# FP4 stages: the gated products' codes scaled in two halves, and ScalarE's anchor placed ahead of both SiLU halves

## The chip, the cores and the metric

The kernel runs on one core of a Trainium2 chip. The metric is the device time of one execution in microseconds (us); less is better. The engines are TensorE (PE in the profile, PEld for its weight loads), VectorE (DVE), ScalarE (ACT), GpSimd (POOL) and SyncE (SP). Each runs its own list of instructions in order, and the lists are tied together by semaphores.

## What is computed

The reference is a six-part residual network on x, of 4 x 1024 tokens by 128 channels: a mixture of experts, softmax attention, the experts again, an FP4 feed-forward, a retention layer, and the same FP4 feed-forward again. The change touches only the two FP4 feed-forwards:

```python
def fp4_quant_dequant(x):                      # blocks of 16 along the last dim
    scale = max(max(abs(xb)) / 6.0, 1e-12)
    q = _GRID[searchsorted(_MID, abs(xb / scale))] * sign(xb) * scale
def fp4_linear(x, w):
    return einsum('bsk,nk->bsn', fp4_quant_dequant(x), fp4_quant_dequant(w))
h = silu(fp4_linear(x, w_gate)) * fp4_linear(x, w_up)      # 128 -> 352
x = x + 0.5 * fp4_linear(h, w_down)                        # 352 -> 128, x is layernormed
```

## The kernel before

The 4096 tokens lie in 32 tiles of 128 rows. The FP4 stages are called with n = 3 and n = 5 (the first and the second FP4 stage below) and walk over eight groups g = 0 to 7 of four tiles, 512 tokens each. For one group the work is this.

- The normalised tokens are quantised: VectorE finds the largest value of each block (L1304), its inverse (L1307 to L1309) and the codes before rounding (L1312). ScalarE computes the "anchor", a scaled absolute value that VectorE needs for rounding (L1315); VectorE rounds in two passes (L1318, L1319) and scales (L1354). This is done two groups ahead. The block maxima of the tokens of g + 2 and of the gated products of g go through the inverse together.
- TensorE transposes the tokens (L1531), ScalarE copies them to SBUF (L1486), and TensorE multiplies them with the gate and up weights (`gate_up`, L1541) in two halves k = 0, 1 of two tiles each, in PSUM banks 0 to 2 and 3 to 5. Each half has 12 matmuls.
- ScalarE takes the SiLU of each half (L1491), and VectorE multiplies it with the up half (L1427). That gives the gated products, 128 x 1408 (four tiles of 352).
- The gated products are quantised in the same way: L1304, the inverse, L1312, ScalarE's anchor (`ffn_hidden_anchor`, 128 x 1408, L1315), two rounding passes (L1318, L1319). The multiplication by the scale is GpSimd's (L1468), in one instruction of 128 x 1408 that writes `hq`.
- TensorE transposes `hq` (`hiddenT`, L1556) in three chunks of the 352 columns (128, 128 and 96), four tiles each, into banks 6, 7 and 6 again; ScalarE copies each chunk out (L1481). The third chunk waits until the first has been copied. Then `down` (L1564) multiplies with the down weights into bank 7, and VectorE adds bank 7 to x (`add`, L1433).

The tiles are called by the memory they share, so `hq`, `hcode`, `hraw` and their anchors all read `qk_all` in the profile, the SiLU output reads `shared`, and all of PSUM reads `PS`.

The order is written out by hand, a list for each engine. In the step of group g, TensorE does `hiddenT(g-1)`, `gate_up(g+1)`, `down(g-1)`, token transposes of g + 2. ScalarE does the copies of `hiddenT(g-1)`, the tokens' anchor of g + 2, SiLU half 0 of g + 1, the hidden anchor of g, SiLU half 1 of g + 1, the normalisation of g + 3, the token copy of g + 2. VectorE does the products of g, the codes of tokens g + 2 and of products g, rounds both, then `add(g-1)`; in the first FP4 stage it also takes layernorm statistics. So POOL's multiplication of group g starts when VectorE's rounding of g ends, and `add(g-1)` follows that rounding on VectorE.

Of the kernel before, what the change touches and what calls it, by code (L numbers as in the profile page):

```python
# [13 lines left out]
ALU = mybir.AluOpType  # L14
# [3 lines left out]
P = 128  # L18
# [3 lines left out]
GT = 4  # L22
GROUPS = TILES // GT
# [18 lines left out]
INNER, FB = 352, 16  # L42
NB_C, NB_I = C // FB, INNER // FB
CHUNKS = [(lo, min(P, INNER - lo)) for lo in range(0, INNER, P)]
# [28 lines left out]
def macaron(nc, a, out):  # L73
    ctx = ExitStack()
    with ctx:
# [11 lines left out]
        ident = sb("ident", [P, P])  # L87
# [3 lines left out]
        def bank(n, count=1):  # L91
            return PS[:, n * BANK:(n + count) * BANK]
# [13 lines left out]
        xT, V = plane, plane[:, :].rearrange("p (t c) -> p t c", c=C)  # L106
# [55 lines left out]
        hraw, ft1, ft2, hq = (carve(HW) for _ in range(4))  # L162
        hcode = ft1
# [7 lines left out]
        tmax, tscale, amax, fscale = largest_all[:, 0:NB_T], scale_all[:, 0:NB_T], largest_all[:, NB_T:], scale_all[:, NB_T:]  # L171
# [20 lines left out]
        def const(n):  # L192
# [13 lines left out]
               for n in (0, 2)}  # L206
# [3 lines left out]
        ffn = stage_sems(ctx, nc, "ffn", "link centred xn xn_first t_raw t_anchor t_code xq xT_ps xT gu silu0 silu h "  # L210
                    "h_raw h_anchor h_code hq hT_ps hT y added")
# [11 lines left out]
        def wait(eng, sem, value):  # L223

            if not isinstance(value, int) or value > 0:
                eng.wait_ge(sem, value)
# [1070 lines left out]
        def q_blocks(v):  # L1297
            return v.rearrange("p (n k) -> p n k", k=FB)

        def q_wide(v, nb):  # L1300
            return v.unsqueeze(2).to_broadcast([P, nb, FB])
# [54 lines left out]
        def ffn_codes(dve, link, n, g, tokens):  # L1356

            c = done_groups(n) + g
            if tokens < GROUPS:
                dve.wait_ge(ffn["xn"], normalised_groups(n) + tokens)  # L1360
                dve.wait_ge(ffn["xq"], done_groups(n) + tokens)
                link.mark(q_largest(dve, fxn[:, tokens % 2, :], tmax))
            link(q_largest(dve, hraw, amax))
            wait(dve, ffn["hq"], c)
            if tokens < GROUPS:
                q_inverse(dve, link, largest_all, scale_all)
                q_codes(dve, fxn[:, tokens % 2, :], tcode, tmax, NB_T, ffn["t_raw"])
            else:
                q_inverse(dve, link, amax, fscale)
            q_codes(dve, hraw, hcode, amax, GT * NB_I, ffn["h_raw"])  # L1370
# [39 lines left out]
        PAIRS, PW = GT // 2, 2 * INNER  # L1410
# [49 lines left out]
        def ffn_pool(pool, n):  # L1460
            s = ffn
            for g in range(GROUPS):
                c = done_groups(n) + g
                if n == 3 and g > 2:
                    ln_finish(pool, 4, g - 3)
                pool.wait_ge(s["h_code"], c + 1)
                wait(pool, s["hT_ps"], 3 * c)
                pool.tensor_tensor(q_blocks(hq), q_blocks(hcode), q_wide(fscale, GT * NB_I), ALU.mult).then_inc(s["hq"], 1)  # L1468
            if n == 3:
                for g in range(GROUPS - 3, GROUPS):  # L1470
                    ln_finish(pool, 4, g)

        def ffn_act(act, n):
            s = ffn
            c0 = done_groups(n)

            def hiddenT(r, c):
                lo, w = CHUNKS[c]
                act.wait_ge(s["hT_ps"], 3 * (c0 + r) + c + 1)
                wait(act, s["y"], c0 + r)  # L1480
                act.activation(hqT[0:w, c, :], bank(6 + c % 2)[0:w, :], ACT.Copy).then_inc(s["hT"], 1)  # L1481

            def tokensT(g):
                act.wait_ge(s["xT_ps"], c0 + g + 1)
                wait(act, s["gu"], (c0 + g) * PAIRS)
                act.activation(xqT, bank(6), ACT.Copy).then_inc(s["xT"], 1)  # L1486

            def silu(g, k):
                act.wait_ge(s["gu"], (c0 + g) * PAIRS + k + 1)
                wait(act, s["h"], (c0 + g - 1) * PAIRS + k + 1)  # L1490
                act.activation(fsg[:, k, :], bank(3 * k, 3)[:, 0:PW], ACT.Silu).then_inc(s["silu"], 1)  # L1491

            ffn_normalise(act, n, 1)
            ffn_tokens_anchor(act, n, 0)
            ffn_normalise(act, n, 2)
            tokensT(0)
            ffn_tokens_anchor(act, n, 1)

            act.activation(fsg[:, 0, 0:1], ident[:, 0:1], ACT.Silu).then_inc(s["silu0"], 1)
            act.wait_ge(s["silu0"], c0 // GROUPS + 1)  # L1500
            for k in range(PAIRS):
                silu(0, k)
            tokensT(1)
            for g in range(GROUPS):
                if g > 0:
                    for c in range(len(CHUNKS)):
                        hiddenT(g - 1, c)
                if g + 2 < GROUPS:
                    ffn_tokens_anchor(act, n, g + 2)
                if g + 1 < GROUPS:  # L1510
                    silu(g + 1, 0)
                ffn_hidden_anchor(act, n, g)
                if g + 1 < GROUPS:
                    silu(g + 1, 1)
                if g + 3 < GROUPS:
                    ffn_normalise(act, n, g + 3)
                if g + 2 < GROUPS:
                    tokensT(g + 2)
            for c in range(len(CHUNKS)):
                hiddenT(GROUPS - 1, c)  # L1520

        def ffn_pe(pe, n):
            s = ffn
            c0 = done_groups(n)

            def tokens(g):
                pe.wait_ge(s["xq"], c0 + g + 1)
                wait(pe, s["hT"], 3 * (c0 + max(g - 2, 0)))
                wait(pe, s["xT"], c0 + g)
                for j in range(GT):  # L1530
                    last = pe.transpose(bank(6)[:, j * P:(j + 1) * P], xq[:, j * P:(j + 1) * P], ident[:, :])  # L1531
                last.then_inc(s["xT_ps"], 1)

            def gate_up(g):
                pe.wait_ge(s["xT"], c0 + g + 1)
                for k in range(PAIRS):
                    wait(pe, s["h"], (c0 + g - 1) * PAIRS + k + 1)
                    for j in range(2):
                        for half in range(2):
                            for to, src, w in ffn_pieces(half, j):  # L1540
                                last = pe.matmul(bank(3 * k, 3)[:, to:to + w], xqT[:, (2 * k + j) * P:(2 * k + j + 1) * P],  # L1541
                                                 wguT[:, src:src + w], start=True, stop=True)
                    last.then_inc(s["gu"], 1)

            def hiddenT(r, c):
                lo, w = CHUNKS[c]
                pe.wait_ge(s["hq"], c0 + r + 1)
                if c == 0:
                    pe.wait_ge(s["xT"], c0 + min(r + 3, GROUPS))
                    wait(pe, s["hT"], 3 * (c0 + r))  # L1550
                elif c == 1:
                    wait(pe, s["added"], c0 + r)
                else:
                    pe.wait_ge(s["hT"], 3 * (c0 + r) + 1)
                for j in range(GT):
                    last = pe.transpose(bank(6 + c % 2)[0:w, j * P:(j + 1) * P],  # L1556
                                        hq[:, j * INNER + lo:j * INNER + lo + w], ident[:, :])
                last.then_inc(s["hT_ps"], 1)

            def down(r):  # L1560
                pe.wait_ge(s["hT"], 3 * (c0 + r + 1))
                for j in range(GT):
                    for c, (lo, w) in enumerate(CHUNKS):
                        last = pe.matmul(bank(7)[:, j * P:(j + 1) * P], hqT[0:w, c, j * P:(j + 1) * P], wdT[0:w, c, :],  # L1564
                                         start=(c == 0), stop=(c == len(CHUNKS) - 1))
                last.then_inc(s["y"], 1)

            tokens(0)
            if n == 5:
                pe.wait_ge(ret["added"], RET_ADDED)  # L1570
            gate_up(0)
            tokens(1)
            for g in range(GROUPS):
                if g > 0:
                    for c in range(len(CHUNKS)):
                        hiddenT(g - 1, c)
                if g + 1 < GROUPS:
                    gate_up(g + 1)
                if g > 0:
                    down(g - 1)  # L1580
                if g + 2 < GROUPS:
                    tokens(g + 2)
            for c in range(len(CHUNKS)):
                hiddenT(GROUPS - 1, c)
            down(GROUPS - 1)


# [439 lines left out]
```

## Time and profile before

| | |
|---|---|
| time, median of 3 runs | 1823.05 us (1821.37 to 1827.81) |
| time of the profiled execution | 1822.8 us |
| span in the profile | 1820.9 us |
| first FP4 stage | from about 1390 to 1528 us of the span |
| second FP4 stage | from about 1696 to 1818 us |

The span runs from the first to the last instruction; the profiled execution took 1.9 us more than its span. A duration behind a line is the time in which the engine was busy with it; the time in brackets ahead of an instruction is how long its engine sat idle before it, with the instruction that ended the wait.

### The profile page before, as it was taken

What the parts mean: (1) busy time and instruction counts of PE and PEld (TensorE: products, weight loads), DVE (VectorE), ACT (ScalarE), POOL (GpSimd) and SP (SyncE); (2) the same over time, 40 slices, a digit from 0 to 9 for tenths busy, and PEclk for the clock granted to TensorE, in tenths of its full rate; (3) what the DMA queues carried; (4) which work ended last, traced back from release to release, by engine and by line L of the source; (5) the groups of instructions that cost most, each with busy time, mean ns of one, the idle gap of its engine ahead of it and who ended that gap; (6) DMA issues with size and microseconds to landing.
All of it is one profiled execution on the core that took longest, in us unless ns stands there. A gap on an engine that the chain in (4) does not pass through costs nothing.

```text
span 1820.9 us, 30152 instructions
## 1 busy us (share of the span) xinstructions
PE 1648.1 (91%) x10801; PEld 962.1 (53%) x10801; DVE 1403.6 (77%) x2337; ACT 990.0 (54%) x1958; POOL 345.4 (19%) x661
## 2 busy tenths in 40 slices
PE   6899999879999999999999888999997787998686
PEld 5788888621111111111111257888886565665565
DVE  5755555789999999999999266555576985999895
ACT  3232234338888888888888742233323543654452
POOL 5310002460000001000000320100010234344211
PEclk9899999979999999999999999999998887999788
DMA  3000000121110100011010001000000000000000
GB/s 129 1 1 0 0 0 18 57 83 38 32 30 24 37 22 22 24 40 32 28 37 10 8 6 53 1 0 0 0 1 1 0 1 0 2 2 2 1 24 24
DMA packets 25301, 35.91 MB, mean 20 GB/s; under 512 B 5808, under 2 KB 19696, under 8 KB 24672
## 3 DMA queue, kind: packets, MB, share of 16 engines
q1 hardware_dynamic: 25184, 34.38, 6.3%
q8 instruction: 70, 1.15, 0.3%
q14 instruction: 47, 0.39, 0.1%
HBM read 22.57 MB, written 8.78 MB: 17 GB/s over the span
## 4 chain that ended last, share of the span: by engine, by line
PE 74%; DVE 12%; ACT 5%; issue 4%; POOL 3%; DMA 0%; POOLq 0%; SPq 0%; ACTq 0%; DVEq 0%
PE PS L963 13%; PE PS L432 12%; PE PS L951 10%; PE PS L421 6%; PE PS L422 6%; PE PS L423 6%; PE PS L940 5%; ACT probs L1035 3%; DVE neg_half L1098 3%; PE PS L1541 3%; PE PS L1621 2%; PE PS L1556 2%; POOL qk_all L1468 2%; PE PS L1631 1%; DVE qk_all L1319 1%
## 5 line engine op out<-in xcount | busy, mean ns | idle before, releaser
L1098 DVE TENSOR_REDUCE neg_half<-PS 128x2 f32<-128x1024 f32 x512 | 601.6, 1220 | 39.7 <-PE PS L940 24.6
L1035 ACT ACTIVATE probs<-PS 128x512 f32<-128x512 f32 x1024 | 528.9, 603 | 112.3 <-PE PS L951 112.2
L515 ACT ACTIVATE shared<-PS 128x512 f32<-128x512 f32 x256 | 152.6, 597 | 374.3 <-PE PS L423 361.5
L951 PE MATMUL PS<-qk_all 51*128 51x512 bf16 x1024 | 279.6, 387 | 17.9 <-ACT probs L1035 12.6
L609 DVE TENSOR_TENSOR shared<-shared,PS 128x512 f32<-128x512 f32 x256 | 174.0, 686 | 156.4 <-ACT shared L515 154.7
L963 PE MATMUL PS<-probs,Vg 128*32 128x512 f32 x2048 | 274.5, 608 | 0.1
L432 PEld LDWEIGHTS PS<-wd,shared 128*128 128x128 f32 x2048 | 249.5, 193 | 11.3 <-issue 0.5
L432 PE MATMUL PS<-wd,shared 128*128 128x128 f32 x2048 | 250.7, 276 | 0.0
L951 PEld LDWEIGHTS PS<-qk_all 51*128 51x128 bf16 x1024 | 71.6, 93 | 338.5 <-ACT probs L1035 319.4
L940 PE MATMUL PS<-qk_all 48*128 48x512 bf16 x1024 | 193.7, 390 | 17.1 <-DVE neg_half L1098 14.9
L617 DVE SCALAR_TENSOR_TENSOR x<-PS,gates,x 128x128 f32 (+1 forms) x512 | 144.0, 344 | 71.6 <-PE PS L432 71.6
L421 PE MATMUL PS<-xT_hi,wg_hi 128*128 (+1 forms) x256 | 115.1, 450 | 10.6 <-DVE shared L609 9.4
L940 PEld LDWEIGHTS PS<-qk_all 48*128 48x128 bf16 x1024 | 49.6, 94 | 137.5 <-DVE neg_half L1098 130.5
L266 POOL TENSOR_TENSOR ln_a<-stats 128x4 f32<-128x4 f32 (+2 forms) x44 | 9.6, 218 | 536.5 <-DVE stats L251 536.4
L422 PE MATMUL PS<-xT_lo,wu_hi 128*128 (+1 forms) x256 | 102.6, 401 | 0.0
L422 PE MATMUL PS<-xT_lo,wg_hi 128*128 (+1 forms) x256 | 102.5, 400 | 0.0
L421 PE MATMUL PS<-xT_hi,wu_hi 128*128 (+1 forms) x256 | 102.3, 400 | 0.0
L423 PE MATMUL PS<-xT_hi,wg_lo 128*128 (+1 forms) x256 | 102.3, 400 | 0.0
L423 PE MATMUL PS<-xT_hi,wu_lo 128*128 (+1 forms) x256 | 101.7, 397 | 0.0
L1541 PE MATMUL PS<-wguT,plane 128*128 128x352 f32 (+4 forms) x384 | 96.0, 411 | 3.0 <-ACT plane L1486 2.3
L1556 PE MATMUL PS<-ident,qk_all 128*128 128x128 f32 (+1 forms) x192 | 44.5, 404 | 50.8 <-POOL qk_all L1468 50.1
L1782 DVE TENSOR_TENSOR shared<-PS,probs 128x512 f32<-128x512 f32 x128 | 79.3, 681 | 5.8 <-PE PS L1621 4.5
(210 smaller groups left out, 2101.7 us busy)
## 6 DMA issues: line engine op xcount, KB each, us to landing
split<-qk_all SPq DMA_DIRECT2D x16, 384.0 KB, 3.2
qk_all<-split SPq DMA_DIRECT2D x64, 96.0 KB
qk_all<-split SPq DMA_DIRECT2D x64, 64.0 KB
qk_all<-split SPq DMA_DIRECT2D x64, 32.0 KB
shared<-OTs SPq DMA_DIRECT2D x60, 32.0 KB
probs<-in_ret_const SPq DMA_DIRECT2D x1, 1538.5 KB, 7.1
qk_all<-negT SPq DMA_DIRECT2D x96, 4.0 KB, 1.7
SC<-inverse SPq DMA_DIRECT2D x3, 512.0 KB, 5.0
```

The lines of the kernel that those rows point to most:

```text
L421: pe.matmul(bank(b), lhs_hi[:, w], hi, start=True, stop=False)
L422: pe.matmul(bank(b), lhs_hi[:, w], lo, start=False, stop=False)
L423: last = pe.matmul(bank(b), lhs_lo[:, w], hi, start=False, stop=True)
L432: last = pe.matmul(bank(4 + e % 2)[:, j * P:(j + 1) * P], h[:, FCH * (e % 2) + f, j * P:(j + 1) * P], wd[:, e * FCH + f, :], start=(f == 0 ...
L515: act.activation(sg[:, f, :], bank(f), ACT.Silu).then_inc(s["silu"], 1)
L609: dve.tensor_tensor(h[:, FCH * (e % 2) + f, :], sg[:, f, :], bank(2 + f), ALU.mult).then_inc(s["h"], 1)
L940: last = pe.matmul(bank(b + strip), qs[at, slot, 0, pair, t * P:(t + 1) * P], qs[at, slot, 1, pair, half * GW:(half + 1) * GW], start=True ...
L951: pe.matmul(bank(RING_AT + use % RING), qs[rows, slot, 1, pair, kt * P:(kt + 1) * P], qs[rows, slot, 0, pair, half * GW:(half + 1) * GW], ...
L963: last = pe.matmul(bank(7)[j * 32:(j + 1) * 32, :], Vg[:, r % 2, kt, j, :], probs[:, n % 2, j, :], start=(kt == 0), stop=(kt == BT - 1))
L1035: act.activation(probs[:, n % 2, STRIPS * strip + pair, :], bank(RING_AT + use % RING), ACT.Exp, scale=ATT_SCALE).then_inc(s["exped"], 1)
L1098: dve.tensor_reduce(neg_half[m % 2][:, i % 2, :, at], bank(use_bank(i, m), 2).rearrange("p (s w) -> p s w", s=STRIPS), AX.X, ALU.max, nega ...
L1541: last = pe.matmul(bank(3 * k, 3)[:, to:to + w], xqT[:, (2 * k + j) * P:(2 * k + j + 1) * P], wguT[:, src:src + w], start=True, stop=True)
```

## The change

GpSimd's multiplication of the codes by their scale is cut into two instructions of 128 x 704 (`PAIRS` is 2, `PW` is 704): half 0 has tiles 0 and 1, half 1 tiles 2 and 3. The semaphore `hq` therefore counts two per group. `hiddenT` on TensorE no longer goes chunk by chunk: it transposes tiles 0 and 1 of chunks 0 and 1, waits for half 1, transposes tiles 2 and 3 of chunks 0 and 1, and then the whole of chunk 2. On ScalarE the hidden anchor of g stands ahead of both SiLU halves of g + 1, where it stood between them.

```diff
-            wait(dve, ffn["hq"], c)
+            wait(dve, ffn["hq"], PAIRS * c)
...
                 wait(pool, s["hT_ps"], 3 * c)
-                pool.tensor_tensor(q_blocks(hq), q_blocks(hcode), q_wide(fscale, GT * NB_I), ALU.mult).then_inc(s["hq"], 1)
+                nb = GT * NB_I // 2
+                for k in range(PAIRS):
+                    half = slice(k * PW, (k + 1) * PW)
+                    pool.tensor_tensor(q_blocks(hq[:, half]), q_blocks(hcode[:, half]), q_wide(fscale[:, k * nb:(k + 1) * nb], nb),
+                                       ALU.mult).then_inc(s["hq"], 1)
...
-                if g + 1 < GROUPS:
-                    silu(g + 1, 0)
                 ffn_hidden_anchor(act, n, g)
                 if g + 1 < GROUPS:
-                    silu(g + 1, 1)
+                    for k in range(PAIRS):
+                        silu(g + 1, k)
...
+            def hiddenT(r):
+
+                def turned(c, pair):
+                    lo, w = CHUNKS[c]
+                    for j in (2 * pair, 2 * pair + 1):
+                        last = pe.transpose(bank(6 + c % 2)[0:w, j * P:(j + 1) * P],
+                                            hq[:, j * INNER + lo:j * INNER + lo + w], ident[:, :])
+                    return last
+
+                pe.wait_ge(s["hq"], PAIRS * (c0 + r) + 1)
+                pe.wait_ge(s["xT"], c0 + min(r + 3, GROUPS))
+                wait(pe, s["hT"], 3 * (c0 + r))
+                turned(0, 0)
+                wait(pe, s["added"], c0 + r)
+                turned(1, 0)
+                pe.wait_ge(s["hq"], PAIRS * (c0 + r + 1))
+                turned(0, 1).then_inc(s["hT_ps"], 1)
+                turned(1, 1).then_inc(s["hT_ps"], 1)
+                pe.wait_ge(s["hT"], 3 * (c0 + r) + 1)
+                turned(2, 0)
+                turned(2, 1).then_inc(s["hT_ps"], 1)
```

TensorE's list before, from the token transposes of one step (L1531) over the three chunks of `hiddenT` (L1556) to the first matmuls of `gate_up` (L1541):

```order
L1531 MATMUL PS<-ident,qk_all 128x128 [waits ffn_xT,ffn_hT,ffn_xq]
L1531 MATMUL PS<-ident,qk_all 128x128 x3
L1556 MATMUL PS<-ident,qk_all 128x128 [waits ffn_hT,ffn_xT,ffn_hq]
L1556 MATMUL PS<-ident,qk_all 128x128 x3
L1556 MATMUL PS<-ident,qk_all 128x128 [waits ffn_added,ffn_hq]
L1556 MATMUL PS<-ident,qk_all 128x128 x3
L1556 MATMUL PS<-ident,qk_all 96x128 [waits ffn_hT,ffn_hq]
L1556 MATMUL PS<-ident,qk_all 96x128 x3
L1541 MATMUL PS<-wguT,plane 128x352 [waits ffn_h,ffn_xT]
```

The same place of the changed kernel, where the lines are L1534, L1553 and L1544:

```order
L1534 MATMUL PS<-ident,qk_all 128x128 [waits ffn_xT,ffn_hT,ffn_xq]
L1534 MATMUL PS<-ident,qk_all 128x128 x3
L1553 MATMUL PS<-ident,qk_all 128x128 [waits ffn_hT,ffn_xT,ffn_hq]
L1553 MATMUL PS<-ident,qk_all 128x128
L1553 MATMUL PS<-ident,qk_all 128x128 [waits ffn_added]
L1553 MATMUL PS<-ident,qk_all 128x128
L1553 MATMUL PS<-ident,qk_all 128x128 [waits ffn_hq]
L1553 MATMUL PS<-ident,qk_all 128x128 x3
L1553 MATMUL PS<-ident,qk_all 96x128 [waits ffn_hT]
L1553 MATMUL PS<-ident,qk_all 96x128 x3
L1544 MATMUL PS<-wguT,plane 128x352 [waits ffn_h,ffn_xT]
```

The count of transposes is the same; four of the eight in chunks 0 and 1 now stand ahead of the wait for the second half of `hq`, and four behind it.

ScalarE's list before, in one step: copies of `hiddenT` (L1481), tokens' anchor (L1315, 512 wide), SiLU (L1491), hidden anchor (L1315, 1408 wide), SiLU, normalisation (L1388):

```order
L1481 ACTIVATE qk_all<-PS 128x512 [waits ffn_hT_ps] x2
L1481 ACTIVATE qk_all<-PS 96x512 [waits ffn_hT_ps]
L1315 ACTIVATE qk_all<-qk_all 128x512 [waits ffn_t_raw]
L1491 ACTIVATE shared<-PS 128x704 [waits ffn_h,ffn_gu]
L1315 ACTIVATE qk_all<-qk_all 128x1408 [waits ffn_h_raw]
L1491 ACTIVATE shared<-PS 128x704 [waits ffn_h,ffn_gu]
L1388 ACTIVATE xn<-x,mean 128x128 [waits ln_rstd,ffn_t_raw]
```

The same step of the changed kernel (L1485 are the copies, L1495 the SiLU):

```order
L1485 ACTIVATE qk_all<-PS 128x512 [waits ffn_hT_ps] x2
L1485 ACTIVATE qk_all<-PS 96x512 [waits ffn_hT_ps]
L1315 ACTIVATE qk_all<-qk_all 128x512 [waits ffn_t_raw]
L1315 ACTIVATE qk_all<-qk_all 128x1408 [waits ffn_h_raw]
L1495 ACTIVATE shared<-PS 128x704 [waits ffn_h,ffn_gu] x2
L1388 ACTIVATE xn<-x,mean 128x128 [waits ln_rstd,ffn_t_raw]
```

The hidden anchor moved from behind the first SiLU half to ahead of it, so it no longer stands behind that half's wait for `gate_up`.

## Rows read from the trace of the kernel before

**Rows 1.** The page's chain of work that ended last, by engine

```profile
PE 74%; DVE 12%; ACT 5%; issue 4%; POOL 3%; DMA 0%; POOLq 0%; SPq 0%; ACTq 0%; DVEq 0%
```

**Rows 2.** The chain in one group, second FP4 stage: start, duration (us), engine, tile, line

```profile
1739.31 2.60 POOL qk_all L1468
...
1741.95 2.93 PE PS L1556 x12
1744.89 2.89 PE PS L1541 x12
...
1747.80 0.03 ACT shared L1491
...
1748.45 1.38 ACT qk_all L1315
...
1749.85 1.64 DVE qk_all L1318
...
1753.21 2.60 POOL qk_all L1468
```

**Rows 3.** Timeline: VectorE's first rounding pass of the products, with idle before

```profile
1427.84 1.62 DVE L1318 SCALAR_TENSOR_TENSOR qk_all<-qk_all 128x1408 f32<-128x1408 bf16 x1 [2.21 <-ACT qk_all L1315]
...
1441.97 1.62 DVE L1318 SCALAR_TENSOR_TENSOR qk_all<-qk_all 128x1408 f32<-128x1408 bf16 x1 [0.64 <-ACT qk_all L1315]
...
1485.64 1.62 DVE L1318 SCALAR_TENSOR_TENSOR qk_all<-qk_all 128x1408 f32<-128x1408 bf16 x1 [1.06 <-ACT qk_all L1315]
...
1499.91 1.62 DVE L1318 SCALAR_TENSOR_TENSOR qk_all<-qk_all 128x1408 f32<-128x1408 bf16 x1 [3.49 <-ACT qk_all L1315]
...
1512.16 1.62 DVE L1318 SCALAR_TENSOR_TENSOR qk_all<-qk_all 128x1408 f32<-128x1408 bf16 x1 [1.44 <-ACT qk_all L1315]
...
1722.04 1.62 DVE L1318 SCALAR_TENSOR_TENSOR qk_all<-qk_all 128x1408 f32<-128x1408 bf16 x1 [1.59 <-ACT qk_all L1315]
...
1735.95 1.62 DVE L1318 SCALAR_TENSOR_TENSOR qk_all<-qk_all 128x1408 f32<-128x1408 bf16 x1 [0.42 <-ACT qk_all L1315]
...
1763.64 1.62 DVE L1318 SCALAR_TENSOR_TENSOR qk_all<-qk_all 128x1408 f32<-128x1408 bf16 x1 [0.30 <-ACT qk_all L1315]
...
1777.37 1.62 DVE L1318 SCALAR_TENSOR_TENSOR qk_all<-qk_all 128x1408 f32<-128x1408 bf16 x1 [0.23 <-ACT qk_all L1315]
...
1791.05 1.62 DVE L1318 SCALAR_TENSOR_TENSOR qk_all<-qk_all 128x1408 f32<-128x1408 bf16 x1 [3.68 <-ACT qk_all L1315]
```

**Rows 4.** Timeline of the group of rows 2: copy, third chunk, down, add

```profile
1743.09 0.60 ACT L1481 ACTIVATE qk_all<-PS 128x512 f32<-128x512 f32 x1 [2.94 <-PE PS L1556]
...
1743.80 0.66 PEld L1556 LDWEIGHTS PS<-ident,qk_all 128*96 128x96 f32 x4 [0.29 <-issue]
...
1750.14 2.84 PE L1564 MATMUL PS<-wdT,qk_all 128*128 128x128 f32 x24
...
1753.05 0.68 DVE L1433 TENSOR_TENSOR x<-PS,x 128x512 f32<-128x512 f32 x1
```

**Rows 5.** GpSimd's groups by shape: count, then busy us, mean ns, idle before

```profile
L1468 POOL TENSOR_TENSOR qk_all<-qk_all 128x1408 f32<-128x1408 f32 x16 | 41.4, 2588 | 178.9 <-DVE qk_all L1319 167.6 <-issue 11.2
...
L812 POOL TENSOR_TENSOR probs<-probs,qk_all 128x1024 f32<-128x1024 f32 x8 | 17.0, 2128 | 0.0
...
L740 POOL TENSOR_TENSOR xn<-x,mean 128x512 f32<-128x512 f32 x4 | 4.2, 1041 | 0.0
```

**Rows 6.** Timeline: the last group's transposes and down, second FP4 stage

```profile
1808.51 2.96 PE L1556 MATMUL PS<-ident,qk_all 128*128 128x128 f32 x12 [4.88 <-POOL qk_all L1468]
...
1812.15 5.29 PE L1564 MATMUL PS<-wdT,qk_all 128*128 128x128 f32 x24 [0.68 <-ACT qk_all L1481]
```

**Rows 7.** Busy time in three stretches: length, PE, PEld, DVE, ACT, POOL, then the granted clock

```profile
1728.40:1731.90 3.50, 3.50 (x14) 2.67 (x13) 3.36 (x6) 1.79 (x3) 0.00 (x0) 0.52 0.01 2
1731.90:1739.50 7.60, 7.60 (x51) 6.42 (x49) 7.07 (x8) 5.69 (x12) 0.19 (x1) 1.00 0.01 2
1581.70:1670.00 88.30, 85.84 (x1051) 56.75 (x1050) 85.18 (x217) 51.20 (x173) 38.66 (x63) 1.00 0.01 2
```

More of the change, by code:

```diff
@@ L1543, in gate_up @@
                     last.then_inc(s["gu"], 1)
[L1545 to L1558, printed above, removed]
+            def hiddenT(r):
[17 more added lines that the diff above has]
+                turned(2, 1).then_inc(s["hT_ps"], 1)
             def down(r):
@@ L1574, in ffn_pe @@
                 if g > 0:
-                    for c in range(len(CHUNKS)):
-                        hiddenT(g - 1, c)
+                    hiddenT(g - 1)
                 if g + 1 < GROUPS:
@@ L1582, in ffn_pe @@
                     tokens(g + 2)
-            for c in range(len(CHUNKS)):
-                hiddenT(GROUPS - 1, c)
+            hiddenT(GROUPS - 1)
             down(GROUPS - 1)
```

## The prediction

> **What bounds the kernel now.** I read the page's chain first [rows 1]: TensorE carries 74% of what ended last, but over the whole program that says nothing of the two FP4 stages, the only ones the diff touches (about 138 and 122 us long). So I followed the chain through one group of the second FP4 stage [rows 2]. It runs in a ring: GpSimd scales the products of one group (1739.31), TensorE transposes them (2.93 us) and does the first half of `gate_up` for the group after next (2.89), ScalarE takes that half's SiLU and only then the hidden anchor (1748.45), VectorE rounds, and GpSimd starts the next group at 1753.21. One turn is 13.90 us. The strange link is SiLU to anchor: the anchor needs nothing from `gate_up`, it is only queued behind it.
>
> How much does the link cost? The third view is VectorE's timeline, at the rounding pass that needs the anchor [rows 3]. In the second FP4 stage it sat idle 1.59, 0.42, 0.42, 0.30, 0.23 and 3.68 us in groups 1 to 6 (the row of group 3 is like that of group 2), in the first 2.21 and 0.64 in groups 1 and 2, nothing in 3 and 4, 1.06 in 5 and 3.49 in 6. Group 7 has no `gate_up` ahead of its anchor and still waits 1.44: that is the anchor itself, exposed because there are no tokens left to round meanwhile. Elsewhere VectorE goes from one instruction to the next. So VectorE is nearly full, and the link can give back at most 2.21 + 0.64 + 1.06 + (3.49 - 1.44) = 5.96 us in the first stage and 1.59 + 0.42 + 0.42 + 0.30 + 0.23 + (3.68 - 1.44) = 5.20 in the second.
>
> What is late next is `add(g-1)`. It stands behind the rounding on VectorE and needs `down(g-1)`. In the group of rows 2, `down` ends at 1750.14 + 2.84 = 1752.98 and the add starts at 1753.05 [rows 4]: no slack at all. When the rounding comes earlier, the add waits for TensorE in its stead, and everything of the next group on VectorE is queued behind the add.
>
> **The change part by part.** *The anchor ahead of the SiLUs.* Same instructions. The anchor starts as soon as the codes are there, and the tokens' rounding on VectorE covers its 1.38 us, except in groups 6 and 7. SiLU half 0 is put back by up to 1.38 us, but the products that use it come only after the add, which ends 5.9 us after that SiLU starts [rows 2, 4], and `gate_up` half 1 writes other banks. Cost zero; if VectorE had been that far ahead it would be up to 1.38 us a group.
>
> *Two halves on GpSimd.* No row shows 128 x 704 with this broadcast operand. Bounds from the nearest rows: above 1.04 us (L740, 512 wide, also with a broadcast operand) and below 2.13 (L812, 1024 wide) [rows 5]. The line through L740 and L1468 is (2.588 - 1.041) / 896 = 1.73 ns an element, so a half costs 1.041 + 192 x 1.73 ns = 1.37 us. The broadcast operand makes L740 the nearer kind. Both halves then land after about 2.75 us in place of 2.60, the first after 1.4. The GPSIMD Engine Reference of the Trainium skill (§3.1) gives about 2.6 cycles an element, which at its 1.2 GHz is 1.53 us for 704 elements without the dispatch. By that figure the whole instruction would be 3.05 us, and the row has 2.588, so the row decides; with 1.53 the next paragraph's gain would be nothing, which is the second rival below.
>
> *Transposes.* Before, TensorE starts 2.64 us after GpSimd's start, takes 0.244 us for each of twelve, and the third chunk starts at 1743.80, that is 4.49 us after GpSimd [rows 2, 4]. It waits for the copy of chunk 0, which began at 1743.09, 0.16 us after the fourth transpose. Now only two transposes of chunk 0 stand behind the second half: 2.75 + 2 x 0.244 + 0.16 + 0.60 for the copy + 0.11 to the third chunk = 4.11. The first four run in idle time of TensorE, but the copy of chunk 0 is no longer covered by the whole of chunk 1. TensorE's chain from GpSimd to the end of `down` is shorter by 0.38 us. The waits for the token copy and for the add, ahead of the first transposes, are met by then: the add ends at 1753.05 + 0.68, 0.52 us into GpSimd's instruction [rows 2, 4], and the token copy follows `down` closely. ScalarE's copy and GpSimd's next instruction wait for what they waited for before.
>
> *The sum.* Call s how much earlier GpSimd starts on a group, and a how much earlier the add that follows starts. s is the former a plus the wait removed in this group; a is the smaller of this s and the former group's s plus 0.38. First stage: group 1 s = 2.21, a = 0.38; group 2 both 1.02 (the former s is large); 3 and 4 unchanged; group 5 s = 1.02 + 1.06 = 2.08, a = 1.02 + 0.38 = 1.40; group 6 s = 1.40 + 2.05 = 3.45, a = 2.08 + 0.38 = 2.46; group 7 passes 2.46 on. The end of the stage is one more pass of halves, transposes and `down` with nothing beside it [rows 6], 0.38 shorter: 2.84 us. Second stage: group 1 a = 0.38; group 2 0.80; group 3 s = 1.22, a = 1.18; group 4 1.48; group 5 1.71; group 6 s = 3.95, a = 1.71 + 0.38 = 2.09; end 2.47. Together 5.3 us of the 11.2 that the waits seemed to promise. The profiled execution took 1822.8 us, so 1817.5; it stood 0.25 us below the median of the runs shown.
>
> This holds the granted clock as it was. After each idle stretch TensorE runs for some 3.5 us at 0.52 (1.2 GHz nearly throughout), then at 1.00 (2.4 GHz) [rows 7]. If the moment of the rise doesn't move along, work brought forward into the low stretch counts half, which takes 0.19 off at four places: 4.5 us.
>
> **The rivals.**
>
> *The clock stays up.* Four transposes now fall into TensorE's wait for GpSimd, so it is broken into shorter pieces. In the retention stage TensorE was busy 85.84 of 88.30 us and the granted clock was 1.00 [rows 7]. A stretch of 3.5 us at 0.52 costs 3.5 x 0.48 = 1.7 us. With 0.38 + 1.7 in the place of 0.38, except in group 1 and at the ends where TensorE has been idle for longer (4.88 us in rows 6), the recurrence ends at 4.5 us in the first stage (VectorE bounds group 6 at 4.13) and 4.2 in the second: 8.7 us, 1814.1. If group 1 and the ends had it as well, another 6 us. Against it: VectorE still sets the pace, so a faster TensorE idles longer before the next group. The Trainium skill says in TensorE: Matmul & The Clock Gate (The HAM clock gate) that the default state is throttled and activity releases the throttle. By that rule the time would be 1814.1 if the broken wait counts as activity enough, and 1817.5 if not; the trace has both kinds of stretch and none with a wait cut up like this.
>
> *The halves cost what they give.* At 1.55 us a half TensorE's 0.38 is gone. The recurrence with 0 in its place leaves 0, 0.64, 0.64 (group 5) and 1.70 in the first stage, 0.95 in the second: 2.65 us, about 1820. It is also the case in which the edit to GpSimd and TensorE doesn't do what it says and only the anchor counts. For it speaks that a fixed part of each GpSimd instruction is paid twice; against it the line through L740.
>
> *Slower.* If a half costs as much as L812's 2.13, the second lands after 4.2 us, and TensorE's chain is longer by 1.13 us. Then the add waits longer for `down` than VectorE waited for the anchor: the recurrence with -1.13 ends at -2.5 and -3.6, 1829 us. It decides from about 1.7 us a half on. Against it: 704 elements would cost as much as 1024, while 1408 cost 2.588.
>
> **How the numbers follow.** What a measurement of this kernel can tell from no change is about 0.3%, 5.5 us. Chances: the forecast 0.44, the clock 0.28, the halves that give nothing 0.18, slower 0.10. The forecast's 5.3 lies just under the bound, and with the uncertainty of the base runs (1821.37 to 1827.81) I count a little under half of it as faster. That makes faster 0.28 + 0.20 = 0.48, same 0.24 + 0.18 = 0.42, slower 0.10. The range goes from 1811.5, which holds the clock case with part of its extra, to 1821.5, which holds the second rival; outside stay the slower case and the clock case with all of its extra. The forecast alone has 1816.5 to 1818.5.
>
> **What the new profile would show.** The rounding pass of the products no longer waits for the anchor but for 1.4 us in groups 6 and 7. The add waits for `down` instead: about 1.8 us in group 1 of the first stage, 1.2 in the second, 0.7 in group 5, 1 in group 6 of the first and 1.9 of the second, and next to nothing in the others. A half on GpSimd reads 1.37 us. TensorE's third chunk starts about 4.1 us after GpSimd's first half. The middle groups of the second stage take about 13.5 us a turn. Wrong would be: halves of 1.55 us or more, an add that waits in every group, a token copy or an add that ends later than the first half and holds up TensorE there, or a granted clock that stays at 1.00 through the transposes.

## The result, and the profile after

The changed kernel took 1816.13 us (median of 6 runs, 1814.85 to 1821.89) against 1823.08 before (6 runs): ratio 0.996, 95% interval 0.9942 to 0.9978. Two later comparisons on other occasions gave 0.9985 (0.997 to 1.0001, 12 runs) and 0.9964 (0.9941 to 0.9987, 12 runs). The three ratios lie 0.15 to 0.4% below one; the interval of the second reaches just past one, so that comparison alone would not tell the change from none. The stage lengths below say more. The forecast was 1817.5, 5.3 us less; the medians of the three comparisons are 6.95, 1.80 and 6.01 us below those of before.

The profiled execution of the change was the slowest of its six, 1821.89 us, and comparing spans (1820.0 against 1820.9) would mislead. The difference lies far ahead of the FP4 stages, in the second mixture of experts, whose code is the same. The two windows, of before and of the change, start at the same time and end at the same instruction of GpSimd (the columns are those of [rows 7]):

```profile
1070.00:1141.00 71.00, 62.31 (x378) 52.01 (x376) 53.11 (x157) 23.70 (x39) 9.88 (x31) 0.95 0.12 36
```

```profile
1070.00:1146.80 76.80, 68.91 (x390) 55.70 (x387) 53.41 (x157) 23.70 (x39) 9.90 (x31) 0.88 0.11 34
```

Nearly the same work (TensorE has 378 and 390 records in them) took 5.8 us more at a granted clock of 0.88 instead of 0.95. Steps of 5 to 6 us of this kind occur in both kernels: the 29 runs of before on one later occasion lie at 1820.6 to 1823.9 (20 of them), 1826.9 to 1829.8 (8) and 1833.6. A second trace of the change without the step has a span of 1814.2 us. So I compare stage by stage.

The page's chain by engine [rows 1] gives VectorE 14% in place of 12%:

```profile
PE 74%; DVE 14%; ACT 5%; issue 4%; POOL 3%; DMA 0%; POOLq 0%; ACTq 0%; DVEq 0%
```

The timeline of VectorE answers to [rows 3]: rounding passes of the products (L1318, groups 1 and 6) and adds (L1433, 1 and 6 of the first stage, 1, 3, 5 and 6 of the second):

```profile
1431.25 1.62 DVE L1318 SCALAR_TENSOR_TENSOR qk_all<-qk_all 128x1408 f32<-128x1408 bf16 x1
1436.48 0.69 DVE L1433 TENSOR_TENSOR x<-PS,x 128x512 f32<-128x512 f32 x1 [1.96 <-PE PS L1574]
...
1501.62 1.62 DVE L1318 SCALAR_TENSOR_TENSOR qk_all<-qk_all 128x1408 f32<-128x1408 bf16 x1 [1.44 <-ACT qk_all L1315]
1507.79 0.69 DVE L1433 TENSOR_TENSOR x<-PS,x 128x512 f32<-128x512 f32 x1 [2.88 <-PE PS L1574]
...
1727.43 0.69 DVE L1433 TENSOR_TENSOR x<-PS,x 128x512 f32<-128x512 f32 x1 [1.16 <-PE PS L1574]
...
1754.66 0.69 DVE L1433 TENSOR_TENSOR x<-PS,x 128x512 f32<-128x512 f32 x1 [0.33 <-PE PS L1574]
...
1781.92 0.69 DVE L1433 TENSOR_TENSOR x<-PS,x 128x512 f32<-128x512 f32 x1 [0.38 <-PE PS L1574]
...
1793.98 0.69 DVE L1433 TENSOR_TENSOR x<-PS,x 128x512 f32<-128x512 f32 x1 [0.52 <-PE PS L1574]
```

No rounding pass waits for the anchor any more, except 1.44 us in groups 6 and 7 where no tokens cover it. The waits reappear two instructions further down the same engine's list (the second rounding pass lies between), at the add, and what ends them is `down` (L1574). GpSimd's halves answer to [rows 5]:

```profile
L1471 POOL TENSOR_TENSOR qk_all<-qk_all 128x704 f32<-128x704 f32 x32 | 43.7, 1387 | 171.1 <-DVE qk_all L1319 152.2 <-issue 19.0
```

The transposes answer to [rows 4], here after group 0 of the first stage:

```profile
1421.87 2.73 POOL L1471 TENSOR_TENSOR qk_all<-qk_all 128x704 f32<-128x704 f32 x2 [24.94 <-DVE qk_all L1319]
1423.31 1.11 PE L1553 MATMUL PS<-ident,qk_all 128*128 128x128 f32 x4 [4.07 <-POOL qk_all L1471]
...
1424.65 1.12 PE L1553 MATMUL PS<-ident,qk_all 128*128 128x128 f32 x4 [0.23 <-POOL qk_all L1471]
1425.38 1.09 ACT L1485 ACTIVATE qk_all<-PS 128x512 f32<-128x512 f32 x2 [3.25 <-PE PS L1553]
...
1426.03 1.09 PE L1553 MATMUL PS<-ident,qk_all 128*96 128x128 f32 x4 [0.26 <-ACT qk_all L1485]
```

Four transposes run in the old wait, and the third chunk starts 4.16 us after GpSimd (4.49 before in the group of [rows 4]), held by the copy as forecast. This is not so in every group. After group 1 of the first stage:

```profile
1434.60 2.73 POOL L1471 TENSOR_TENSOR qk_all<-qk_all 128x704 f32<-128x704 f32 x2 [10.00 <-DVE qk_all L1319]
...
1436.94 0.58 ACT L1490 ACTIVATE plane<-PS 128x512 f32<-128x512 f32 x1
...
1437.62 1.06 PE L1553 MATMUL PS<-ident,qk_all 128*128 128x128 f32 x8 [0.73 <-POOL qk_all L1471]
```

The first half of the codes is there after some 1.4 us, at 1436.0, but the transposes start only at 1437.62. The row names GpSimd, but the first of them need only the first half and the token copy (L1490), and the copy ends at 1437.52. By then the second half is there too, so no transpose ran ahead of it. The third chunk starts at 1439.15, 4.55 us after GpSimd; in this group it was 4.08 before. In group 6 of that stage only two transposes ran ahead, and the other six waited until the late add had freed bank 7:

```profile
1508.53 0.87 PE L1553 MATMUL PS<-ident,qk_all 128*128 128x128 f32 x6 [0.56 <-DVE x L1433]
```

There the third chunk starts 4.84 us after GpSimd (1509.88 against 1505.04), where it was 4.05 before. So in these two groups the early transposes brought nothing of the 0.38 us.

The chain of the second stage [rows 2] now runs mostly along VectorE, and touches GpSimd and TensorE only in every second group:

```profile
1766.52 1.64 DVE qk_all L1319
...
1768.23 2.74 POOL qk_all L1471 x2
...
1771.01 0.45 PE PS L1553 x2
...
1771.49 0.61 ACT qk_all L1485
...
1772.14 1.09 PE PS L1553 x4
1773.23 5.98 PE PS L1544 x24
1779.21 2.69 PE PS L1574 x24
...
1781.92 0.69 DVE x L1433
```

Last the granted clock, which answers to [rows 7]: `gate_up` for group 7 of the first stage, and then the transposes of groups 2, 3 and 5 of the second stage with what follows them.

```profile
1494.60:1501.90 7.30, 6.35 (x22) 4.80 (x21) 5.68 (x8) 3.06 (x4) 3.61 (x11) 0.53 0.01 2
...
1743.90:1747.40 3.50, 3.15 (x11) 2.17 (x12) 3.36 (x5) 1.68 (x3) 0.00 (x0) 0.54 0.00 0
1755.80:1766.00 10.20, 9.00 (x55) 7.36 (x56) 9.96 (x13) 5.38 (x9) 1.34 (x1) 1.00 0.01 2
...
1783.00:1791.00 8.00, 6.78 (x36) 5.25 (x37) 6.39 (x8) 3.70 (x5) 1.36 (x2) 1.00 0.01 2
```

The clock fell in every group before. Now it stays at 2.4 GHz in every second group of the second stage. In the first stage it still falls in groups 2 to 5. The place of the first row, in the step of group 6, has 6.8 us at 1.2 GHz where before there were 3.4. One other place has 6.8 us now (1450.6 to 1457.5, in the step of group 3), and before there were also two such places (1475.8 to 1482.6 and 1506.5 to 1513.3): the falls moved.

TensorE's wait ahead of the transposes alternates with the clock. These are the first transposes of groups 2 to 5 of the second stage:

```profile
1742.44 0.66 PE L1553 MATMUL PS<-ident,qk_all 128*128 128x128 f32 x4 [3.34 <-POOL qk_all L1471]
...
1755.85 0.66 PE L1553 MATMUL PS<-ident,qk_all 128*128 128x128 f32 x4 [0.79 <-POOL qk_all L1471]
...
1769.67 0.66 PE L1553 MATMUL PS<-ident,qk_all 128*128 128x128 f32 x4 [2.51 <-POOL qk_all L1471]
...
1783.07 0.66 PE L1553 MATMUL PS<-ident,qk_all 128*128 128x128 f32 x4 [0.74 <-POOL qk_all L1471]
```

After the waits of 3.34 and 2.51 us the clock fell, after those of 0.79 and 0.74 it did not. That fits a simple account: a group at the low clock ends TensorE's work late, so TensorE waits less for the next group, the clock stays up there, TensorE is early again and waits long. It is read from the rows; no experiment separates it.

### The profile page after: what moved, and what is told of

Its sections match the earlier page's. It is cut to its first block, busy times and chain, and to the rows that moved or that the text cites. A ratio compares the mean times of both kernels' runs of the same rounds, so it can differ in the third digit from the quotient of the medians.

```text
span 1820.0 us, 30137 instructions
## 1 busy us (share of the span) xinstructions
PE 1649.3 (91%) x10801; PEld 954.5 (52%) x10801; DVE 1403.8 (77%) x2337; ACT 988.6 (54%) x1958; POOL 348.1 (19%) x677
## 4 chain that ended last, share of the span: by engine, by line
PE 74%; DVE 14%; ACT 5%; issue 4%; POOL 3%; DMA 0%; POOLq 0%; ACTq 0%; DVEq 0%
PE PS L963 14%; PE PS L432 12%; PE PS L951 10%; PE PS L421 6%; PE PS L422 6%; PE PS L423 6%; PE PS L940 5%; DVE neg_half L1098 3%; ACT probs L1035 3%; PE PS L1544 3%; PE PS L1629 2%; PE PS L1574 1%; POOL qk_all L1471 1%; PE PS L1639 1%; DVE qk_all L1319 1%
## 5 line engine op out<-in xcount | busy, mean ns | idle before, releaser
L1544 PE MATMUL PS<-wguT,plane 128*128 128x352 f32 (+4 forms) x384 | 96.1, 412 | 3.0 <-ACT plane L1490 2.3
L1553 PE MATMUL PS<-ident,qk_all 128*128 128x128 f32 (+1 forms) x192 | 41.0, 353 | 49.8 <-POOL qk_all L1471 42.6
```

## The experiments

All stage lengths run from GpSimd's first start on products to the start of the last add; "between" runs from there to GpSimd's first start in the second stage, and is mostly the retention stage. Its code is the same in all. "Sum" is the three together.

| kernel | first FP4 stage | second | between | sum | ratio to before, 95% interval |
|---|---|---|---|---|---|
| before | 111.10 | 106.51 | 183.70 | 401.31 | |
| change, three traces | 109.82, 109.89, 109.92 | 102.97, 103.00, 102.94 | 181.91, 181.89, 181.95 | 394.70, 394.78, 394.81 | 0.996, 0.9985, 0.9964 (above) |
| anchor only | 110.56 | 105.55 | 184.62 | 400.73 | 1.0006 (0.9988 to 1.0025) |
| halves only | 110.59 | 103.53 | 184.62 | 398.74 | 1.0009 (0.9993 to 1.0024) |
| GpSimd's halves without early transposes | 110.64 | 105.67 | 184.68 | 400.99 | one run |
| idle filled | 105.27 | 99.57 | 183.29 | 388.13 | 0.9934 (0.9912 to 0.9957) |
| third bank | 105.14 | 98.88 | 183.27 | 387.29 | 0.9933 (0.9918 to 0.9947) |
| third bank, idle filled | 105.13 | 99.52 | 183.36 | 388.01 | 0.9929 (0.9905 to 0.9954) |
| add later | 104.72 | 99.89 | 186.41 | 391.02 | one run |
| add later, idle filled | 101.32 | 97.37 | 186.31 | 385.00 | 0.9915 (0.9883 to 0.9947) |
| add later, third bank | 100.54 | 99.10 | 184.63 | 384.27 | 0.990 (0.9871 to 0.993) |

**The anchor only.** The kernel before, with

```diff
-                if g + 1 < GROUPS:
-                    silu(g + 1, 0)
                 ffn_hidden_anchor(act, n, g)
                 if g + 1 < GROUPS:
-                    silu(g + 1, 1)
+                    for k in range(PAIRS):
+                        silu(g + 1, k)
```

> The kernel before with the anchor ahead of both SiLU halves and nothing else. My theory (the wait of the rounding for the anchor turns into a wait of the add for down, and only TensorE's chain decides how much is left): the recurrence of the prediction with 0 in the place of 0.38, that is 2.6 us less than before, about 1820.5, rounding passes that no longer wait except 1.44 us in groups 6 and 7, and adds that wait about 2.2 us in group 1 of the first FP4 stage and 1.6 in the second. Rival (the two edits add up, and the anchor carries the gain because the 11 us of waits vanish): 6 us or more less than before, and adds that don't wait.

The waits moved as expected in group 1: the add waits 2.17 us in the first stage (2.2 expected) and 1.36 in the second (1.6). The add of group 1 in the timeline of the first:

```profile
1430.44 0.69 DVE L1433 TENSOR_TENSOR x<-PS,x 128x512 f32<-128x512 f32 x1 [2.17 <-PE PS L1563]
```

That is 14.84 us after GpSimd's start, where it was 14.87 before: of 2.21 us of wait removed, 0.03 are left. The stages gained 0.5 and 1.0 us, less than my 2.6 together, and the whole program nothing that can be told. The clock may be a reason: the low stretch in the step of group 6 of the first stage is 6.8 us here too, and the add waits 2.94 us there. The rival, that the anchor alone carries the gain, fell.

**The halves only.** The changed kernel with that edit undone.

> The changed kernel with ScalarE's order as before (SiLU half 0, anchor, SiLU half 1). My theory: TensorE's chain is 0.38 us shorter in each turn of the ring, so groups that waited gain 0.38 each: 1.9 us in the first FP4 stage and 2.4 in the second, about 1819 in all; the rounding passes still wait for the anchor, each a little less. Rival (the granted clock stays up because TensorE's wait is cut up, and that is what brings the time): 6 us or more less than before, with the clock at 1.00 through the transposes of most groups.

The rounding of group 1 still waits for the anchor, 2.04 us in place of 2.21:

```profile
1427.38 1.63 DVE L1318 SCALAR_TENSOR_TENSOR qk_all<-qk_all 128x1408 f32<-128x1408 bf16 x1 [2.04 <-ACT qk_all L1315]
```

So 0.17 us came out of 0.38, near the 0.19 of work brought forward at the low clock. The stages gained 0.5 and 3.0 us (I had 1.9 and 2.4), and 0.9 were lost again between them. In the stages the two edits about add up: 1.5 us for the anchor, 3.5 for the halves, 4.8 for the change (1.2 and 3.5). The halves are the larger part, 3.0 of the 3.5 us of the second stage, but not in the way of my sum. Of the 3.0, 1.1 come at the add of group 6 and 1.1 in the last pass, from the last but one add to the last; the steps up to the adds of groups 1 to 5 are only 0.04 to 0.4 us shorter each. The time at the low clock in that stage is 34.0 us in place of 37.9, so the clock probably has a part in it. The rival, that a wait cut up keeps the clock up in most groups, is refuted: in the second stage the clock dropped in groups 1 to 4 as before, and stayed up only in group 5. What differs by more than the parts is the stage between, 0.9 us longer with either edit alone and 1.8 shorter with both; so by the sum the edits alone save 0.6 and 2.6 us, the change 6.5 to 6.6.

**The change again.**

> The changed kernel once more, unedited, for a second trace. In its first trace the first FP4 stage gained 1.3 us (I had 2.8) and the second 3.5 (I had 2.5), and the granted clock fell in some groups and not in others. If these are only where the idle stretches happened to lie against the clock's falls and rises, the split over the two stages and the groups in which the clock stays at 1.00 will be others here, with a time again near 1816. If it belongs to the program, the same groups stay up, and group 6 of the first stage again has some 7 us of low clock.

The same waits came back to 0.04 us, with the same 7 us of low clock in group 6 and the clock up in the same groups. So in these executions it belongs to the program. A third time gave the same again, and its expectation was:

> The changed kernel unedited, timed once more, because its two comparisons gave 0.996 and 0.9985. Nothing of the change is in question: the stages by trace should be 109.8 and 103.0 us again. If the spread of both kernels comes from steps of 5 to 6 us in stages that the change doesn't touch, the lowest cluster is near 1816 against 1821 to 1823 of before, and the ratio lies between the two.

The lowest cluster of the change was 1811.1 to 1812.2 on that occasion, against 1817.5 to 1819.1 for before.

**GpSimd's halves without early transposes.** The changed kernel, where TensorE waits for both halves and goes chunk by chunk:

```diff
-                pe.wait_ge(s["hq"], PAIRS * (c0 + r) + 1)
+                pe.wait_ge(s["hq"], PAIRS * (c0 + r + 1))
...
                 turned(0, 0)
+                turned(0, 1).then_inc(s["hT_ps"], 1)
                 wait(pe, s["added"], c0 + r)
                 turned(1, 0)
-                pe.wait_ge(s["hq"], PAIRS * (c0 + r + 1))
-                turned(0, 1).then_inc(s["hT_ps"], 1)
                 turned(1, 1).then_inc(s["hT_ps"], 1)
```

> The changed kernel with GpSimd's two halves, but TensorE waits for both and transposes chunk by chunk as before. By my theory the halves alone cost 2.75 - 2.60 = 0.15 us in TensorE's chain and give nothing: against the anchor alone, the add of group 1 starts 0.1 to 0.2 us later after GpSimd's start of group 0 (it was 14.84 and 14.04 us), and the time is that of the anchor alone or a little more. If the halves themselves gave something, it would be as fast as the change.

Both stages are within 0.12 us of the anchor only, and the add of group 1 starts 14.84 and 13.97 us after GpSimd (14.84 and 14.04 there), so the 0.1 to 0.2 us that I expected as the price do not show. (Its whole time, 1833.2, has 11 us of the steps ahead of the FP4 stages: its first GpSimd start is at 1426.87, the second trace of the change has it at 1415.95.) The halves on GpSimd cost nearly nothing and give nothing by themselves; what the halves-only kernel gained comes from the transposes that they let run early.

**The idle filled.** The changed kernel, with transposes whose results are overwritten:

```diff
-                pe.wait_ge(s["hq"], PAIRS * (c0 + r) + 1)
                 pe.wait_ge(s["xT"], c0 + min(r + 3, GROUPS))
                 wait(pe, s["hT"], 3 * (c0 + r))
+                for _ in range(8):
+                    pe.transpose(bank(6)[:, 0:P], ident[:, :], ident[:, :])
+                pe.wait_ge(s["hq"], PAIRS * (c0 + r) + 1)
                 turned(0, 0)
...
                 turned(1, 0)
+                for _ in range(4):
+                    pe.transpose(bank(6)[:, 2 * P:3 * P], ident[:, :], ident[:, :])
                 pe.wait_ge(s["hq"], PAIRS * (c0 + r + 1))
```

> The changed kernel with extra transposes of the identity into a free part of bank 6, 8 ahead of TensorE's wait for the first half of the codes and 4 ahead of its wait for the second; their results are overwritten. They do no work, they only keep TensorE busy where it waited. If the low clock is what holds the adds up (7 us of it in group 6 of the first FP4 stage, 3.4 us in others), the granted clock stays at 1.00 from group 2 on, the adds of group 6 no longer wait 2.9 and 0.5 us, and the two FP4 stages together take 3 to 5 us less than in the change, about 1812. If the clock isn't the cause, the 12 transposes only add up to 1.6 us a group where TensorE has no slack, and the time is 3 us or more above the change.

This one shows what the low clock costs. The windows from group 1 to group 6 of both stages, of this kernel and then of the change:

```profile
1427.00:1507.00 80.00, 65.85 (x444) 54.60 (x442) 74.53 (x99) 38.64 (x72) 29.63 (x62) 1.00 0.00 1
1716.00:1794.00 78.00, 64.57 (x435) 53.61 (x432) 72.61 (x81) 37.66 (x69) 16.43 (x13) 1.00 0.05 14
```

```profile
1429.00:1509.00 80.00, 65.01 (x370) 52.41 (x369) 72.47 (x98) 38.44 (x73) 29.27 (x62) 0.87 0.00 1
1721.00:1799.00 78.00, 60.54 (x361) 49.17 (x360) 71.79 (x80) 38.61 (x71) 15.86 (x12) 0.93 0.05 14
```

With useless work in the wait the granted clock was 1.00 throughout these windows, the waits of the add fell from 1.96 and 2.88 us to 0.89 and 0.26 in the first stage, and the stages took 4.6 and 3.4 us less than in the change, where I had 3 to 5 for both; the median was 1809.28 us. In group 6 of the second stage the add waits longer than in the change, 0.98 us in place of 0.52, which I did not expect. Of the 3.4 us of that stage 2.1 come in its last pass. The stage between took 1.4 us more than in the change, so the sum is 6.6 us less and not 8.0. The Trainium skill's sentence in TensorE: Matmul & The Clock Gate (The HAM clock gate), that activity releases the throttle, agrees with these windows.

**The third bank.** The changed kernel, with the third chunk in a bank of its own:

```diff
-                        last = pe.transpose(bank(6 + c % 2)[0:w, j * P:(j + 1) * P],
+                        last = pe.transpose(bank((6, 7, 3)[c])[0:w, j * P:(j + 1) * P],
...
                 turned(1, 0)
+                pe.wait_ge(s["h"], PAIRS * (c0 + min(r + 2, GROUPS)))
+                turned(2, 0)
                 pe.wait_ge(s["hq"], PAIRS * (c0 + r + 1))
                 turned(0, 1).then_inc(s["hT_ps"], 1)
                 turned(1, 1).then_inc(s["hT_ps"], 1)
-                pe.wait_ge(s["hT"], 3 * (c0 + r) + 1)
-                turned(2, 0)
                 turned(2, 1).then_inc(s["hT_ps"], 1)
```

and in `gate_up`, ahead of half 1, a wait for the copy of that chunk; ScalarE's copy reads it from bank 3.

> The changed kernel with the third chunk of the transposes in PSUM bank 3, which is free until the second half of gate_up, so it no longer waits for the copy of the first chunk, and with its tiles 0 and 1 transposed ahead of the second half of the codes. TensorE then has six transposes behind the second half and no wait: 2.75 + 6 x 0.244 = 4.2 us from GpSimd's start to the end of the transposes at the low clock, where the change has about 5.1. My theory (the add waits for TensorE's chain in groups 1, 5 and 6): the recurrence with 0.38 + 0.8 gives 10 us less than before, some 4 to 5 less than the change, about 1812. Rival (VectorE alone sets the pace since the change, and TensorE's chain is hidden): as fast as the change.

1808.82 us where I had 1812, and 8.8 us less in the stages than the change, where I had 4 to 5. After group 0 of the first stage TensorE runs through without a gap:

```profile
1417.45 2.89 PE L1555 MATMUL PS<-ident,qk_all 128*128 128x128 f32 x12 [4.07 <-POOL qk_all L1471]
...
1420.14 4.27 PE L1546 MATMUL PS<-wguT,plane 128*128 128x352 f32 x16
```

The transposes end 4.33 us after GpSimd's start at 1416.01, near the 4.2. The low clock lasts 5.0 us from there instead of 8.3, and the add of group 1 of that stage no longer waits. The rival, that VectorE alone sets the pace since the change, fell: TensorE's chain is what the change left. How the 4.7 and 4.1 us divide between the shorter chain and the clock this kernel doesn't tell; its time at the low clock is 5.9 us less in the first stage and 3.4 us more in the second.

**The third bank and the idle filled.** The kernel with the third bank, with the eight extra transposes ahead of the first wait and not the four ahead of the second.

> The third chunk in bank 3 with 8 such extra transposes ahead of the wait for the first half. With the short chain and the clock up VectorE should be the only bound left: adds without a wait in groups 1 to 5 and at most 1 us in group 6. From the trace of the third-bank kernel the waits left are 2.1 us in the first FP4 stage and 1.2 in the second: 2 to 3 us less than it, about 1806. If the extra transposes cost more than the clock gives, it is at 1809 or above.

The 2 to 3 us that I expected did not come: 105.13 and 99.52 us, no better than either. The clock still fell in some groups here, where only the first wait is filled (21.9 and 20.1 us at the low clock against 15.2 and 6.5 with both filled). In the second stage no add waits up to the last but one, and at that add this kernel is 1.3 us ahead of the third bank alone. The last pass then takes 10.2 us in place of 8.3, and loses it again: the granted clock is 0.54 over it here and 0.79 there.

**The add later.** On VectorE, in the changed kernel:

```diff
+            products(0)
             for g in range(GROUPS):
-                products(g)
...
+                if g + 1 < GROUPS:
+                    products(g + 1)
                 if g > 0:
                     add(g - 1)
```

> The changed kernel with the products of g + 1 ahead of add(g-1) on VectorE, so that they fill the time in which the add waits for down. By my theory (the wait at the add holds back everything behind it on VectorE) the 1.7 us of products move into the waits of group 1 (2.0 and 1.2 us) and of group 6 of the first stage (2.9), and GpSimd's group 2 comes 1.7 and 1.2 us earlier after group 1: both FP4 stages together 3 to 4 us less than in the change. If the time goes by TensorE's ring alone, reordering VectorE changes nothing, or costs what bank 7 is freed later (the add ends 1.7 us later).

Both stages together took 8.2 us less than in the change, twice my estimate; by the sum it is 3.7, as the stage between took 4.5 more. In group 6 of the first stage the products fill the wait, which is 0.83 us in place of 2.88:

```profile
1504.07 1.68 DVE L1427 TENSOR_TENSOR qk_all<-shared,PS 128x704 f32<-128x704 f32 x2
...
1506.58 0.69 DVE L1433 TENSOR_TENSOR x<-PS,x 128x512 f32<-128x512 f32 x1 [0.83 <-PE PS L1576]
```

The whole time of its one run, 1819.8, says little: GpSimd's first start came at 1423.45, 7.5 us later than in the change's second trace.

**The add later, with each of the two.**

> The filled wait and the later add together. Counted from GpSimd's first start to the last add, the change took 109.8 and 103.0 us in the two FP4 stages, the filled wait 105.3 and 99.6, the later add 104.7 and 99.9. If the two cure the same thing (the add's wait for down), together they give little more than each: about 104 and 98.5, and some 1807 in all. If they cure different things their gains add up: about 100 and 96.5, and 1802.

101.3 and 97.4: in the stages the gains add up in part, and no add waits but the last. The stage between took 186.31 us again, and the ratio, 0.9915, cannot be told from the 0.9934 of the filled wait alone.

> The third bank and the later add together. The third bank alone took 105.1 and 98.9 us. VectorE is then the only bound in groups 1 to 5, at 13.4 us a group or 14.2 with statistics, so at best 12.7 + 13.4 + 4 x 14.2 + 13 + 12 + 9.7 = 104 in the first stage and 98 in the second: about 1806 in all. Rival: the later add frees bank 7 later, and the four early transposes wait for it, so it is no faster than the third bank alone, 1809.

100.5 and 99.1, and 1806.5 us. Its ratio of 0.990 and its sum of 384.27 are the lowest of all, but the interval overlaps with those of the filled wait and of the third bank. In the first stage the bank freed later does no harm. The second stage gained nothing over the third bank alone (98.88), where I had 98: its last pass takes 10.6 us, with the granted clock at 0.52. Its last adds of the first stage:

```profile
1507.76 0.68 DVE L1433 TENSOR_TENSOR x<-PS,x 128x512 f32<-128x512 f32 x1
1516.09 0.69 DVE L1433 TENSOR_TENSOR x<-PS,x 128x512 f32<-128x512 f32 x1 [6.09 <-PE PS L1578]
```

## Why the prediction came near, and where it missed

- **The waits for the anchor go.** Right in every group, and the remaining 1.44 us in groups 6 and 7 as said. A middle turn of the second stage takes 13.54 us (GpSimd's starts from 1741.00 to 1781.63), 13.5 forecast.
- **The price of a half.** 1.387 us against 1.37 from the line through L740. The rival of halves that cost what they give needed some 1.55 us and fell, and so did the slower one, which needed 1.7. (Redone, that rival's first stage comes out at -2.8 and not -2.5 us; its total stays at 1829.) The GPSIMD Engine Reference in the Trainium skill (§3.1) gives about 2.6 cycles an element; the estimate from it, 1.53 us, was too high here, and the measurement decides.
- **The third chunk.** 4.16 us after GpSimd in group 0 at the low clock, 4.11 forecast; the exposed copy was read rightly. But that the token copy and the add are over by then does not hold in every group. In the first stage the copy in group 1 and the add in group 6 ended later than the first half and held the transposes (4.55 and 4.84 us), which the prediction had named as a sign of being wrong. Its sum took the 0.38 us for every group.
- **The waits go to the add.** Group 1: 1.96 and 1.16 us, forecast 1.8 and 1.2. Group 5 of the first stage: none, forecast 0.7. Group 6: 2.88 and 0.52, forecast 1.0 and 1.9. The place was right, the sizes at groups 5 and 6 were not.
- **The clock as it was.** This is the main step that failed, and one of the prediction's signs of being wrong came out in part: the clock stayed at 1.00 through the transposes of groups 1, 3 and 5 of the second stage. Time below full clock, summed from windows of 0.5 us, went from 45.9 to 41.7 us in the first stage and from 37.8 to 27.2 in the second. In group 6 of the first stage the low stretch doubled (6.8 us in place of 3.4, an estimated 1.7 us of lost work), the add there waits 2.88 us in place of 1.0, and that stage gave 1.2 us where I had 2.84. In the second the clock stayed up in every second group, as in the rival that was given 0.28, and it gave 3.5 where I had 2.47. The two misses nearly cancel, 4.8 against 5.3, and that is luck. With the clock held up the add of group 6 waits 0.26 us, so the low clock does hold it up; how much of each stage's gain is the clock's is not separated.
- **Nothing outside the FP4 stages.** The untouched stage between them took 1.8 us less, in all three traces of the change, and 0.9 more after the anchor or the halves alone. It starts at another point against the clock's falls and rises. That this is the cause is argued, not shown: the time at the low clock in it was 30.4 us before, 21.5 in the change and 27.6 with either edit alone, and the last, with less low clock than before, takes longer.
- **The total.** 6.95 us in the first comparison is 4.8 and 1.8 of these and some rest; the later ratios, 0.15 and 0.36%, show how much the 5 to 6 us steps elsewhere blur.

What stays open is whether the length of TensorE's wait alone decides that the clock falls (in the first stage it fell after waits of 1.1 to 1.7 us as well), and which execution takes a step in the stages ahead.

## What to carry to other kernels

A wait that is removed goes to the next thing that is late on the same engine: look further down that engine's list, and price the removal by the slack there (0.07 us here), not by the wait. Work that stands ready behind a waiting instruction is worth moving ahead of it: that took a further 8.2 us from the two stages, where the change had taken 4.7, though 4.5 of them came back in the stage between. When an engine's chain decides, look at its clock as well as at its instructions, and compare stages between fixed points where untouched stages vary by more than the effect.

## What the hardware showed that was not expected

- Twelve useless transposes a group made two stages 8 us shorter together; the granted clock then stayed at 1.00 instead of 0.87 and 0.93 from group 1 to group 6.
- The pattern of the clock's falls came back group by group in three executions of the same program, 0.1 us apart in the stage lengths, although the stages began 3.9 to 9.8 us apart.
- An untouched stage of 184 us took between 181.9 and 186.4 us depending on what ran ahead of it.
